# Attention followed by a mixture of experts on eight cores: the plan made before the block boundary, projections moved to the starts of head pairs, expert weights copied to bf16 in DRAM

**Trace summary.** The page is one execution under the profiler, slowest core; times in us unless marked ns, Lnnn a source line. Parts: engine busy times, 40 slices in busy tenths (PEclk is TensorE's granted clock), DMA queues, the critical chain, the costliest instruction groups (busy, mean ns, idle before and its releaser), DMA issues. The chain is left out here.

```text
span 1863.6 us, 33009 instructions; the slowest of 8 cores (1838.0 to 1863.6 us)
## 1 busy us (share of the span) xinstructions
PE 1493.5 (80%) x10402; PEld 844.6 (45%) x10402; DVE 692.2 (37%) x1928; ACT 802.4 (43%) x1096; POOL 407.0 (22%) x461
## 2 busy tenths in 40 slices
PE   3877887878888889898986057999999998788770
PEld 2333233322233212222222046899999996566550
DVE  3466566644444433333126523332333221000164
ACT  0144665676667678888970022111111112222223
POOL 1000011210110111111200333111002105777650
PEclk8889698988999978999986557999999999999995
DMA  8411011210110142001000453589997989785567
GB/s 147 68 23 23 2 36 39 58 30 18 29 30 12 40 69 52 30 18 63 13 1 29 91 135 102 99 147 150 158 157 120 157 135 236 144 150 109 129 187 248
DMA packets 88531, 162.29 MB, mean 87 GB/s; under 512 B 13177, under 2 KB 57993, under 8 KB 87984
## 3 DMA queue, kind: packets, MB, share of 16 engines
q0 software_dynamic: 38032, 108.08, 32.8%
q1 hardware_dynamic: 50336, 52.11, 9.2%
HBM read 206.35 MB, written 40.21 MB: 132 GB/s over the span
## 5 line engine op out<-in xcount | busy, mean ns | idle before, releaser
L645 ACT ACTIVATE PT<-pS 128x1024 bf16<-128x1024 f32 (+3 forms) x640 | 540.2, 904 | 230.9 <-PE pS L571 193.7
L1120 PE MATMUL pGU<-W,XT 128*128 x4524 | 552.0, 277 | 51.6 <-issue 47.7
L1120 PEld LDWEIGHTS pGU<-W,XT 128*128 128x128 bf16 x4524 | 435.0, 99 | 142.4 <-issue 88.9
L590 PE MATMUL pAV<-PT,Vs 128*128 128x512 bf16 (+3 forms) x1280 | 382.5, 379 | 81.6 <-DVEq L723 48.7
L571 PE MATMUL pS<-QZ,KT 64*128 64x512 bf16 (+3 forms) x1280 | 246.6, 379 | 31.1 <-ACT PT L645 28.6
L1200 ACT ACTIVATE sG<-pGU 128x512 bf16<-128x512 f32 x110 | 64.5, 587 | 340.8 <-PE pGU L1120 340.8
L571 PEld LDWEIGHTS pS<-QZ,KT 64*128 64x128 bf16 x1280 | 68.0, 94 | 290.5 <-issue 286.8
L590 PEld LDWEIGHTS pAV<-PT,Vs 128*128 128x128 bf16 x1280 | 85.5, 100 | 230.1 <-issue 209.7
L1235 DVE TENSOR_TENSOR hN<-sG,pGU 128x512 bf16<-128x512 bf16 x110 | 74.1, 673 | 277.6 <-ACT sG L1200 277.4
L1063 POOL DMA_INDIRECT ybuf<-ys,dest x156 | 155.1, 994 | 80.8 <-ACT ys L1215 44.0
L1215 ACT ACTIVATE ys<-pGU,wslot 128x256 bf16<-128x256 f32 x156 | 70.1, 474 | 198.8 <-PE pGU L1120 156.6
(11 more groups left out here) (182 smaller groups left out, 1261.5 us busy)
## 6 DMA issues: line engine op xcount, KB each, us to landing
W<-w_gu POOLq DMA_DIRECT2D x88, 512.0 KB, 16.4
W<-w_dn POOLq DMA_DIRECT2D x32, 512.0 KB
xtt<-xt POOLq DMA_DIRECT2D x16, 512.0 KB, 5.2
xqt<-xq SPq DMA_DIRECT2D x16, 512.0 KB, 4.3
out_q<-og SPq DMA_DIRECT2D x16, 512.0 KB, 3.3
hsp<-hT SPq DMA_DIRECT2D x63, 128.0 KB, 9.8
XT<-hsp SPq DMA_DIRECT2D x9, 896.0 KB, 30.1
xfd<-xsc SPq DMA_DIRECT2D x16, 256.0 KB, 2.1
```

The lines of the kernel that those rows point to most:

```text
L590: te.matmul(pAV[i][:, q:512], Vf[:, c:c + 128], PT[n % NPT][:, i, q:512], start=(kc == 0), stop=(kc == 8 * g + 7)).then_inc(av, 1)
L645: s.activation(PT[n % NPT][:, :, q:512], pS[n % 2][:, :, q:512], AF.Exp, bias=0.0, scale=SCALE).then_inc(expd, 1)
L1120: return te.add_instruction(mybir.InstMatmult(name=nc.get_next_instruction_name(), start_tensor_calc=first, stop_tensor_calc=final, tile_s ...
```

**Timings so far.**

| | us |
|---|---|
| median of 3 runs (1859.29 to 1939.75) | 1861.27 |
| the profiled execution | 1865.17 |
| its span on the slowest core | 1863.6 |
| TensorE (PE) busy | 1493.5 |
| ScalarE (ACT) busy | 802.4 |
| VectorE (DVE) busy | 692.2 |
| GpSimd (POOL) busy | 407.0 |

**Reference program.**

```python
# x (4, 4096, 1024); 16 heads of 64; 8 experts, top 2, hidden 1408
L_q = exterior(q1, q2)          # from x and the row before it, 6 numbers a head
L_k = exterior(k1, k2)          # exterior: differences of products, divided by their norm
attn = einsum('bqhc,bkhc->bhqk', L_q, L_k @ J6.T) * 6 ** -0.5
attn = softmax(where(causal, attn, -inf))
v = x @ W_v + b_v
x = layernorm(x + einsum('bhqk,bkhd->bqhd', attn, v).reshape(B, T, D) @ W_o + b_o)

scores = softmax(x @ w_router)                 # 8 experts
topk_w, topk_idx = top_k(scores, 2)            # weights divided by their sum
h = silu(x @ w_gate[e]) * (x @ w_up[e])
y = sum over the two experts of weight * (h @ w_down[e])
x = layernorm(x + y)
```

**Modification.** The counting matmul and the plan move from the second block to the end of the first. Pieces "kq" of the side work are put at starts of head pairs, and their work on VectorE is cut in two; the reciprocal of a pair's sums comes one step later. From step 24 on, every fifth step GpSimd issues a DRAM to DRAM transfer that casts one expert's weights to bf16, 80 for gate and up (chunks 1 to 10) and 32 for down; the second block loads from those copies, down from SyncE's queue. Chunk 1 is loaded after the eighth gather, the four buffers of gathered rows are cleared by GpSimd. The last rows are normalized one piece earlier, and in the last layer norm VectorE takes 512 columns of 1024 in place of 256, with the statistics of the next block of rows ahead of it.

```diff
@@ -156,11 +189,26 @@
         lo, hi = step_base(g) + (LAG + 8 if g else 8), step_base(g + 1) - 8 * (g + 1) - 4
         if g == NG - 1:
             lo, hi = lo + 6, hi - 24
+        pos = [lo + (hi - lo) * i // len(seq) for i in range(len(seq))]
+        starts = [step_no(g, p, 0) + LAG for p in range(8) if lo <= step_no(g, p, 0) + LAG < hi]
+        fixed = {}
         for i, x in enumerate(seq):
-            at_step[lo + (hi - lo) * i // len(seq)].append(x)
+            if x[0] == "kq" and starts:
+                b = min(starts, key=lambda s: abs(s - pos[i]))
+                if b not in fixed.values() and all(b > fixed[m] for m in fixed):
+                    fixed[i] = b
+        for b in starts:
+            if b not in fixed.values():
+                i = min((i for i in range(len(seq)) if i not in fixed), key=lambda m: abs(pos[m] - b))
+                if all((b > fixed[m]) == (i > m) for m in fixed):
+                    fixed[i] = b
+        for i, b in fixed.items():
+            pos = [min(s, b) if m < i else max(s, b) if m > i else b for m, s in enumerate(pos)]
+        for s, x in zip(pos, seq):
+            at_step[s].append(x)
     final = []
     for pair in range(32):
-        n = last_step(pair) + LAG + 5
+        n = last_step(pair) + LAG + 6
         if n < NSTEP:
             at_step[n].append(("bc", pair, 0))
         else:
@@ -188,12 +236,13 @@
     at_step = {"rn": [[] for _ in range(NSTEP)], "lk": [[] for _ in range(NSTEP)],
                "var": [[] for _ in range(NSTEP)], "ln": [[] for _ in range(NSTEP)],
                "hl": [[] for _ in range(NSTEP)], "xb": [[] for _ in range(NSTEP)],
-               "re": [[] for _ in range(NSTEP)], "rp": [[] for _ in range(NSTEP)], "xq": [[] for _ in range(NSTEP)],
+               "re": [[] for _ in range(NSTEP)], "rp": [[] for _ in range(NSTEP)], "xq": [[] for _ in range(NSTEP)], "ex": [[] for _ in range(NSTEP)],
                "send": [[] for _ in range(NSTEP)]}
     for (kind, i, k), n in SIDE_STEP.items():
         if kind == "kq":
-            at_step["rn"][min(n + 3, SIDE_STEP["turn", i, 0])].append(i)
-            at_step["lk"][min(n + 3, SIDE_STEP["turn", i, 0])].append(i)
+            at_step["ex"][n + 1].append(i)
+            at_step["rn"][min(n + 4, SIDE_STEP["turn", i, 0])].append(i)
+            at_step["lk"][min(n + 4, SIDE_STEP["turn", i, 0])].append(i)
         if kind == "wo" and k == 0:
             at_step["xb"][max(n - 4, 0)].append(i)
             at_step["xq"][max(n - 10, 0)].append(i)
...
@@ -216,11 +265,11 @@
 
 
 AFTER = after_table()
-PAIR_END = {last_step(i) + LAG + 1: i for i in range(31)}
+PAIR_END = {last_step(i) + LAG + 2: i for i in range(31)}
 
 
...
@@ -402,6 +452,13 @@
                 if nxt < 16 and n - 1 >= max(SIDE_STEP["v", nxt - 2, 3], SIDE_STEP.get(("kq", nxt - 2, 0), 0)):
                     load_x(nxt)
                     nxt += 1
+                m = (n - WD_STEP) // 5
+                if n >= WD_STEP and (n - WD_STEP) % 5 == 0 and m < NE * (NHC - 1):
+                    c, e = divmod(m, NE)
+                    g.dma_start(out=wgub_h[c + 1][:, e, :], in_=wgu_h[c + 1][:, e, :]).then_inc(wgub_in[c + 1], 16)
+                if n >= WD_STEP and (n - WD_STEP) % 5 == 0 and 0 <= m - NE * (NHC - 1) < NCOL * NE:
+                    q, e = divmod(m - NE * (NHC - 1), NE)
+                    g.dma_start(out=wdb_h[q][:, e, :], in_=wd_h[q][:, e, :]).then_inc(wdb_in, 16)
                 if n >= W0_STEP and (n - W0_STEP) % 4 == 0 and (n - W0_STEP) // 4 < NE:
                     e = (n - W0_STEP) // 4
                     if e == 0:
...
@@ -603,6 +660,8 @@
                 attend(n)
             for x in FINAL:
                 side_work(x)
+            te.wait_ge(ranked, NSLOT)
+            te.matmul(pS[0][:, 0, 0:8], cst[:, 128:256], maccb[:], start=True, stop=True).then_inc(count, 1)
 
         @blk.scalar
         def _(s):
@@ -669,6 +728,8 @@
                     two = kk[:, s, 64:128].rearrange("p (i h) -> p i h", i=4).unsqueeze(1).to_broadcast([128, 4, 4, H])
                     v.tensor_tensor(outer[:, s], one, two, ALU.mult)
                 v.drain()
+
+            def exterior_rest(j):
                 Lb = L[j % 2]
                 v.tensor_tensor(Lb[:, 0:3:2, 0:3, :], outer[:, 0:3:2, 0, 1:4, :], outer[:, 0:3:2, 1:4, 0, :], ALU.subtract)
                 v.tensor_tensor(Lb[:, 0:3:2, 3:5, :], outer[:, 0:3:2, 1, 2:4, :], outer[:, 0:3:2, 2:4, 1, :], ALU.subtract)
...
@@ -885,6 +947,8 @@
                     v.tensor_tensor(PT[n % NPT][:, :, q:q + 128], PT[n % NPT][:, :, q:q + 128],
                                     cst[:, 256:384].unsqueeze(1).to_broadcast([128, 2, 128]), ALU.mult)
                     v.drain().then_inc(masked, 1)
+                for j in AFTER["ex"][n]:
+                    exterior_rest(j)
                 for j in AFTER["lk"][n]:
                     scale_kq(j)
                 for t in AFTER["ln"][n]:
...
@@ -909,21 +973,62 @@
                     choose(t - 1)
                 if kind == "rk" and t == NSLOT - 1:
                     choose(t)
-                if kind == "xh":
+                if kind == "wo" and k and t > LATE:
+                    norm_rows(t - 1)
+                    split_late(t - 1)
+                if kind == "xh" and t == NSLOT - 1:
                     norm_rows(t)
                     split_late(t)
                 take_side(x)
-
-
-def phase_d(nc, st, sem, at, wgu_h, wd_h, out_h, xdisp_h, xfd_h, hsp_h, ybuf_h,
-            ident, ctab, cst, maccb, epsb, w0_in):
+            v.wait_ge(count, 1)
+            v.tensor_copy(plan.n_t[:], pS[0][:, 0, 0:8])
+            v.drain()
+            v.tensor_tensor(plan.cmpk[:], plan.n_t[:].unsqueeze(2).to_broadcast([128, NE, 16]),
+                            ctab[:, C_THR:C_THR + 16].unsqueeze(1).to_broadcast([128, NE, 16]), ALU.is_gt)
+            v.drain()
+            v.reduce_sum(plan.blk_t[:], plan.cmpk[:], axis=AX.X)
+            v.drain()
...
+
+
+def phase_d(nc, st, sem, at, wgub_h, wgub_in, wdb_h, wdb_in, out_h, xdisp_h, xfd_h, hsp_h, ybuf_h,
+            ident, ctab, cst, maccb, epsb, w0_in, plan):
     ps = lambda *a: st.enter_context(nc.psum_tensor(*a))
     XT = at("XT", [128, NQUAD, 8, 512], BF16, A_XT)
     WB = [w0_in[0], at("W1", [128, NE, 2048], BF16, A_W1)]
     WE = at("WEA", [128, NE, 768], BF16, A_EA)
     WF = at("WEB", [128, NE, 256], BF16, A_EB)
     HR = at("HR", [128, NHC - NSPILL, NI * 128], BF16, A_HR)
-    tab = at("tab", [128, NI, 12], I32, A_TAB)
     wslot = at("wslot", [128, NI], F32, A_WSLOT)
     dest = at("dest", [128, NI], U32, A_DEST)
     sG = [at("sG%d" % i, [128, 4, 128], BF16, A_SG + 1024 * i) for i in range(2)]
...
@@ -1012,26 +1096,17 @@
         @blk.gpsimd
         def _(g):
             def load_gu(c):
+                g.wait_ge(wgub_in[c], 128)
                 if c >= 2:
                     g.wait_ge(gu, NQUAD * (c - 1))
                 for e in range(NE):
-                    g.dma_start(out=WB[c % 2][:, e, :], in_=wgu_h[c][:, e, :]).then_inc(w_in[c % 2], 16)
-
-            def load_down(q, e):
-                if q % 2 == 0:
-                    g.dma_start(out=WB[1][:, e, :], in_=wd_h[q][:, e, 0:2048]).then_inc(wd_in[0], 16)
-                    if q:
-                        g.dma_start(out=WE[:, e, :], in_=wd_h[q][:, e, 2048:2816]).then_inc(wd_in[0], 16)
-                else:
-                    g.dma_start(out=WB[0][:, e, :], in_=wd_h[q][:, e, 0:2048]).then_inc(wd_in[1], 16)
-                    g.dma_start(out=WF[:, e, :], in_=wd_h[q][:, e, 2048:2304]).then_inc(wd_in[1], 16)
-                    g.dma_start(out=XT[:, e, 7, :], in_=wd_h[q][:, e, 2304:2816]).then_inc(wd_in[1], 16)
+                    g.dma_start(out=WB[c % 2][:, e, :], in_=wgub_h[c][:, e, :]).then_inc(w_in[c % 2], 16)
 
             rows = g.to_reg(NE * 2048 - 1)
+            for k in range(4):
+                g.memset(xg[k][:], 0.0)
+            g.drain()
             visits = g.to_reg(2 * NSLOT * 128 - 1)
-            load_gu(1)
-            g.wait_ge(planned, 1)
-            g.wait_ge(zeroed, 1)
             for i in range(NI):
                 if i >= 4:
                     g.wait_ge(row_t, i - 3)
@@ -1039,26 +1114,15 @@
                 g.indirect_dma_start(xg[i % 4][:].bitcast(I32), None, xdisp_h,
                                      bass.IndirectOffsetOnAxis(ap=idx[:, i:i + 1], axis=0),
                                      bounds_check=rows, oob_is_err=False).then_inc(row_in[i % 4], 16)
+                if i == 7:
+                    load_gu(1)
             g.wait_ge(row_t, NI)
             g.wait_ge(metad, NI)
             for c in range(2, NHC):
                 load_gu(c)
-                if c == NSPILL + 2:
-                    for k in range(NT):
-                        g.wait_ge(spill[k], 16 * (NQUAD * NSPILL // NT))
-                    for e in range(NE):
-                        g.dma_start(out=WE[:, e, :], in_=wd_h[0][:, e, 2048:2816]).then_inc(wd_in[0], 16)
```

(175 more changed lines are left out.)

**After the run.** The edit cost 3.6% of the run time.

The changed kernel takes 1930.33 us (median of 4 runs, 1923.17 to 1957.61) against 1861.37 us: ratio 1.0362, 95% interval 1.0311 to 1.0412, slower. Its profiled execution took 1923.17 us, with a span of 1921.6 us on the slowest core, 58.0 us over the 1863.6 us of before. Executions in which the cores of one die ran at a lower granted clock are left out of every ratio and comparison, so a median may lie above the runs that the ratio rests on.

A forecast was written before the change was run, and what follows sets the result against it. It took TensorE's waits to bound the join and attention, TensorE itself gate and up, and GpSimd's shared queue the down stage. 1861 - 25 - 15 - 20 + 5 - 4 = 1802 us; predicted 1804, between 1772 and 1845.

The forecast's parts named there:

- room enough, but I charge 5 us: Attention: 112 copies, some 370 us of full DMA, fit where the DMA share is 0.11; charged 5 us.
- The strongest way to end on the other side: Copies hold up inputs and rows in GpSimd's queue, attention's 930 us a tenth longer: about 1895 us; slower, chance 0.07.
- The join of the two blocks, 25 of TensorE's 43 us of waiting gained: Block boundary: planning earlier and eight gathers ahead of the second chunk's weights save 25 of 43 us.
- Nothing to gain in gate and up: Gate and up stage: TensorE is busy without a gap, so halving what is read is worth nothing.
- 15 us in the down stage, from GpSimd's queue: Down stage: moving weight loads to SyncE brings the later rate to the earlier one, about 15 us gained.
- 20 of 77 us of attention's waits: Attention: pieces placed at pair boundaries may save 20 of 77 us TensorE waits for finished heads and masks.
- 4 us for the last rows and the tail: End of the kernel: changes to the last rows and the tail give perhaps 4 us.

The follow-up runs named there:

- whole copies: Kernel before plus 112 unused DRAM to DRAM copies of all columns at the change's steps, drains kept: 1939.07 and 1945.08 us.
- half copies: Kernel before plus 112 unused copies at the same steps, each of half the columns, drains kept: 1879.25 us, ratio 1.0040.

**Why the prediction was wrong.**

The main cause: GpSimd's drains. The change issues 112 copies from GpSimd between pieces of row work that end in a drain, and the drain, which signals to VectorE and TensorE, does not end until the copies ahead of it have landed. In the changed kernel one addition of a bias ended at 765.2 us and its drain at 785.2, 0.5 us after the last copy issued ahead of it had landed. VectorE, which takes its work in order, waited 57.8 us in four such waits between 700 and 1000 us, the masks of the current steps stood behind it, TensorE behind the masks; TensorE waited another 28.3 us for the drain of the cast. Attention became 66.5 us longer and the kernel 3.6% slower. With the same copies at the same steps, and the three pieces of row work signalled by the instruction itself, the changed kernel took 1871.68 us in place of 1930.33, and attention ended 58.0 to 67.9 us earlier on each of the eight cores. In the kernel before, the copies alone gave 1939.07 and 1945.08 us, and with that signalling 1872.63 us, a ratio of 1.0032 (0.9993 to 1.0071).

- **The copies: "room enough, but I charge 5 us".** This step failed. It priced the copies as DMA time beside attention, and put at nothing, without a reason, who stands behind them in the issuing engine's own program; that cost some 60 us. The traffic itself was priced well: with the drains gone, attention ran at a DMA share of 1.01 between 700 and 970 us and became 3.2 us longer as the mean of the eight cores (6.1 shorter to 12.6 longer). Counting full DMA time over a whole stretch hid two things. GpSimd issues the copies in bursts, eight of them in 4.2 us at 657 us, so a drain finds many ahead of it. And what a drain costs depends on how soon its signal is wanted: one of 48.0 us, from 660 us on, held VectorE for 11.3 us, and one of 24.6 us, from 761 us on, for 19.0 us. In the kernel before, the bias had lain ready for 40.2 us in the first of these places and for 0.1 us in the second when VectorE took it.
- **The strongest way to end on the other side** was named as copies holding up inputs and rows in GpSimd's queue, attention longer by a tenth, 1895 us. The place and the size of the stretch were right (66.5 us against 93 us), the mechanism only half: rows were late because of a drain, not because their transfers queued, and a chance of 0.07 was too little for it.
- **The join of the two blocks, 25 of TensorE's 43 us of waiting gained.** Right in kind, too high in size: from the last exponential to the first gate and up product the time fell by 15.1 to 24.7 us on the eight cores, 19.2 on average. Of this 5.4 us came back before the down stage. TensorE still waits 16.0 us for the first gathered rows, in place of 31.2, and behind the first gate and up products it now waits 8.4 us for the rows of the ninth gather, which stands behind the second chunk's weights.
- **Nothing to gain in gate and up.** Right: 682 products in 70 us in place of 680, at half the DMA share.
- **15 us in the down stage, from GpSimd's queue.** Wrong. GpSimd's busy time in the stage fell from 186.9 to 151.1 us, and the stage took as long as before (0.8 us less as the mean of the eight cores, between 9.0 less and 6.1 more). The gaps on TensorE there, 45.2 us before and 51.1 us after, are put down to "issue", an engine that waits for nothing that the profile shows, and a busy GpSimd beside them was no evidence that it set the rate. What sets it stays open.
- **20 of 77 us of attention's waits.** Wrong, and hidden by the drains. With them gone, the waits for heads and masks did fall, from 77.2 to 36.4 us, but the wait for ScalarE's exponentials rose from 28.6 to 71.1 us, so the three together went from 105.8 to 107.5. Why the exponentials came later is not shown: ScalarE was busy for 223.7 of 270 us there, and for 234.0 before. Attention took 975.2 us as the mean of the eight cores with the whole change, and as much with the copies alone, both signalled by the instruction itself: the moved pieces gained nothing.
- **4 us for the last rows and the tail.** Not seen: from the last down result to the end it is 50.1 us in place of 47.6, and 4.7 us more as the mean of the eight cores.

So of the 59 us that the terms added up to (25 + 15 + 20 + 4 - 5), only the join's gain was real. Without the drains it is 12.3 us as the mean of the eight cores, and more than that is lost elsewhere: 3.2 us in attention, 7.0 us between the first gate and up product and the first down result, 4.8 us at the end. The change without the drains' cost ends 0.3% above the kernel before (1.0005 to 1.0055).

Two statements of the Trainium skill bear on this. "DMA: Bandwidth & Descriptors", in the section "SWDGE vs HWDGE vs iDMA", says that a transfer that casts can be issued from GpSimd only; this case's traces are in line with it, since the transfers that cast are all in GpSimd's queue. By that statement the copies could not simply go to another engine. "Perfetto Trace Analysis", in "DMA Instruction — SWDGE (GPSIMD)", says that the profile's end of such an instruction is the end of writing descriptors and not of moving data; the trace agrees, with 0.52 us for the instruction of a down copy and 20.8 us to its landing. A row of GpSimd's timeline thus shows it free of transfers that a drain behind it still waits for.

**What to carry to other kernels.**

Before putting transfers into an engine's program, look for what that engine signals through a drain after them, and who waits for it: here the traffic of the copies cost at most 0.7%, and the drains behind them some 60 us (a ratio of 1.0362 with them, 1.0030 without). Ask also how soon each of these signals is wanted: a long drain behind which nobody stands costs little. Let the instruction signal by itself, and wait on its semaphore where the next instruction reads its result. And before counting a wait as gained, ask which wait ends next: heads and masks gave 41 us, and the exponentials took 42.5 us.

**What the runs showed of the hardware that was not expected.**

A drain on GpSimd ends when the transfers that GpSimd issued before it have landed: at 785.2 us, 20.0 us after its own instruction and 0.5 us after the last copy ahead of it had landed. At one and the same piece it kept GpSimd idle for 17.4 us behind whole copies and for 4.9 us behind half ones. Of the drains with half copies, all 13 that found transfers under way ended 0.2 to 1.1 us after the last had landed. The timeline lists no drain and shows only idle time put down to "issue"; the drain's own line gives its length, up to 48.0 us. A semaphore raised by the instruction itself does not wait for the transfers: the next copies were issued as soon as the addition ended, at 753.37 us, and the low part started 0.21 us after the cast. With DMA at a share of 1.01 in the place of 0.10, TensorE was busy for 238 in place of 246 of 270 us, and attention became 3.2 us longer as the mean of the eight cores.
